# Attention and a mixture of experts on one core: the second expert layer with high and low weights in one 512-column matmul

**Profiler page.** One profiled execution on the slowest core, in us unless ns is written; L12 is line 12 of the kernel. 1 busy time (PEld: TensorE's weight loads), 2 busy tenths in 40 slices (PEclk: granted clock), 3 DMA queues, 4 the chain that ended last, 5 costly groups with the idle time before them and its releaser, 6 DMA issues. The chain is left out here.

```text
span 909.8 us, 22499 instructions
## 1 busy us (share of the span) xinstructions
PE 770.1 (85%) x5931; PEld 649.5 (71%) x5932; DVE 622.8 (68%) x1520; ACT 390.1 (43%) x715; POOL 574.0 (63%) x815
## 2 busy tenths in 40 slices
PE   6999996999996449888989887989588889879886
PEld 5678885878885338766877776978367778767775
DVE  6998999899998758655655654363465656556554
ACT  3555664576666204333333433143133333334331
POOL 5664776788884056666576566366766666665663
PEclk9999997999997559999999999799789999999998
DMA  7887773488885124444344443343533343333330
GB/s 227 251 250 240 237 228 114 137 269 266 267 275 192 53 60 134 131 147 157 118 148 156 142 133 119 112 140 76 159 106 111 106 129 108 97 115 116 96 107 2
DMA packets 82200, 137.20 MB, mean 151 GB/s; under 512 B 10075, under 2 KB 55140, under 8 KB 82032
## 3 DMA queue, kind: packets, MB, share of 16 engines
q0 software_dynamic: 23104, 68.43, 24.9%
q1 hardware_dynamic: 59056, 68.26, 23.9%
HBM read 94.56 MB, written 47.59 MB: 156 GB/s over the span
## 5 line engine op out<-in xcount | busy, mean ns | idle before, releaser
L680 PE MATMUL psum<-work,w1T_high 128*128 128x256 f16 x1248 | 227.4, 285 | 53.5 <-ACT work L1067 36.6
L1059 ACT ACTIVATE work<-psum,slots 128x256 f32<-128x256 f32 x312 | 130.2, 471 | 309.4 <-PE psum L680 233.0
L703 PE MATMUL psum<-w2T_high,slots 128*128 x1248 | 214.7, 277 | 6.2 <-issue 5.1
L680 PEld LDWEIGHTS psum<-work,w1T_high 128*128 x1248 | 124.0, 102 | 85.9 <-issue 67.2
L680 PE MATMUL psum<-work,w1T_low 128*128 128x256 f16 x624 | 177.6, 285 | 3.5 <-issue 3.5
L703 PE MATMUL psum<-w2T_low,slots 128*128 x624 | 172.4, 276 | 1.7 <-issue 1.7
L952 DVE CAST slots<-work 128x512 f16<-128x512 f32 x156 | 71.0, 455 | 138.4 <-ACT work L1059 114.8
L703 PEld LDWEIGHTS psum<-w2T_high,slots 128*128 128x128 f16 x1248 | 119.6, 99 | 23.2 <-issue 9.2
L561 PE MATMUL psum<-slots,work 128*128 (+1 forms) x512 | 124.0, 392 | 7.4 <-ACT slots L991 6.8
L540 POOL DMA_INDIRECT rows_second<-slots x78 | 82.3, 1055 | 66.0 <-issue 35.6
L968 DVE SCALAR_TENSOR_TENSOR slots<-psum,slots 128x256 f32<-128x256 f32 x156 | 68.2, 478 | 78.5 <-remote 63.9
(11 more groups left out here) (126 smaller groups left out, 1125.2 us busy)
## 6 DMA issues: line engine op xcount, KB each, us to landing
work<-in_ctx SPq DMA_DIRECT2D x96, 256.0 KB, 3.5
rows_first<-slots SPq DMA_DIRECT2D x32, 514.0 KB, 3.9
slots<-in_x SPq DMA_DIRECT2D x32, 256.0 KB, 3.8
work<-in_L_ffn_w SPq DMA_DIRECT2D x32, 256.0 KB, 3.2
work<-in_x SPq DMA_DIRECT2D x32, 256.0 KB, 3.1
slots<-rows_first,slots POOLq DMA_INDIRECT x86
rows_second<-slots POOLq DMA_INDIRECT x78
slots<-rows_second,slots POOLq DMA_INDIRECT x78
```

Of the source, the lines that this page charges most:

```text
L680: mm = pe.matmul(h, w1T[pw][:, f, c, bass.ds(e * P, P)], xT[r2][:, (px * HC + c) * GROUP:(px * HC + c + 1) * GROUP], start=(c == 0 and px ...
L703: mm = pe.matmul(y, act16[r2][pa][:, f * GROUP + s * P:f * GROUP + (s + 1) * P], w2T[pw][:, f, bass.ds(e * DIM, DIM)], start=(f == 0 and p ...
L1059: last = act.activation(act32[r2][:, f * GROUP:(f + 1) * GROUP], psum[:, 2 + 2 * r2 + f // 2, (f % 2) * GROUP:(f % 2 + 1) * GROUP], ACT.Ge ...
```

**Timings so far.**

- time, median of 3 runs: 859.92 us (854.1 to 860.61)
- span of the profiled execution: 909.8 us
- TensorE busy: 770.1 us (85%)
- TensorE weight loads: 649.5 us (71%)
- VectorE busy: 622.8 us (68%)
- GpSimd busy: 574.0 us (63%)
- ScalarE busy: 390.1 us (43%)
- L703, second layer, all matmuls: 214.7 + 172.4 us, 1872 matmuls
- L968, its result added: 68.2 us, 156 additions

**Reference program.**

```python
logits = jnp.einsum('th,eh->te', x, router_w)
topk_logits, topk_idx = jax.lax.top_k(logits, 2)
probs = jax.nn.softmax(topk_logits, axis=-1)
...
hmid = jnp.einsum('th,efh->etf', x, w1) + b1[:, None, :]      # 256 -> 512
hmid = jax.nn.gelu(hmid, approximate=False)
y = jnp.einsum('etf,ehf->eth', hmid, w2) + b2[:, None, :]     # 512 -> 256
out = jnp.einsum('eth,te->th', y, combine)
```

**Change tried.** The low and high weights of the second layer move into one tensor, so that one access pattern reaches both. For every 128 hidden numbers and 128 rows, two matmuls take the place of three: the high activations meet the high and the low weights in one matmul of 512 columns, into the two halves of a PSUM bank, and the low activations meet the high weights in one of 256 columns, into the first half. A bank now holds one 128-row half of a group instead of a whole group, so both banks are used by every group. VectorE adds the two halves of a bank to the rows in two passes, each of two operations, and the semaphore `x_sum` counts halves of groups instead of groups.

```diff
--- before.py
+++ after.py
@@ -152,7 +152,8 @@
         slots = sb("slots", [P, BATCH * ROW])
         slots3 = slots[:].rearrange("p (b w) -> p b w", w=ROW)
         w1T = [sb(f"w1T_{p}", [P, FC, HC, EXPERTS * P], F16) for p in ("high", "low")]
-        w2T = [sb(f"w2T_{p}", [P, FC, EXPERTS * DIM], F16) for p in ("high", "low")]
+        w2T_both = sb("w2T_both", [P, 2, FC, EXPERTS * DIM], F16)
+        w2T = [w2T_both[:, p] for p in range(2)]
         smax = sb("smax", [P, 3, 2 * DIM])
         sums = smax[:, 1:3, :]
         ssum = sums[:, 0, :]
@@ -344,6 +345,7 @@
         x_low = sem("x_low")
         x_y = sem("x_y")
         x_bias = sem("x_bias")
+        x_part = sem("x_part")
         x_sum = sem("x_sum")
         ALL = ROUNDS * GROUPS
         LIST_BANK = (4, 1)
@@ -534,7 +536,7 @@
                 if live(i, k, L_G2, ALL):
                     g, r = i + k - L_G2, (k - L_G2) % LANES
                     first = round_of(i, k, L_G2, rnd) == 0
-                    wait_apart(pool, x_sum, g + 1)
+                    wait_apart(pool, x_sum, g * 2 + 2)
                     for s in range(SUB):
                         rows = row_buf[r * SUB + s] if first else row_buf[r * SUB + s][:, X2:X2 + DIM]
                         pool.indirect_dma_start(table[1] if first else out_rows, bass.IndirectOffsetOnAxis(ap=ring_idx[:, r * 4 + 2 + s:r * 4 + 3 + s], axis=0), rows, None,
@@ -695,13 +697,14 @@
                     g, r2 = i + k - L_G2, (k - L_G2) % 2
                     e = pe.value_load(owner_i[0:1, bass.ds(g, 1)], min_val=0, max_val=EXPERTS - 1)
                     pe.wait_ge(x_low, g * 2 + 2)
-                    after(pe, x_sum, g - 1)
                     for s in range(SUB):
-                        y = psum[:, 6 + r2, s * DIM:(s + 1) * DIM]
+                        after(pe, x_sum, g * 2 + s - 1)
                         for f in range(FC):
-                            for pa, pw in ((0, 0), (1, 0), (0, 1)):
-                                mm = pe.matmul(y, act16[r2][pa][:, f * GROUP + s * P:f * GROUP + (s + 1) * P],
-                                               w2T[pw][:, f, bass.ds(e * DIM, DIM)], start=(f == 0 and pa == 0 and pw == 0), stop=(f == FC - 1 and pw == 1))
+                            act_at = slice(f * GROUP + s * P, f * GROUP + (s + 1) * P)
+                            pe.matmul(psum[:, 6 + s, :], act16[r2][0][:, act_at], w2T_both[:, :, f, bass.ds(e * DIM, DIM)], start=(f == 0), stop=False,
+                                      skip_group_check=True)
+                            mm = pe.matmul(psum[:, 6 + s, 0:DIM], act16[r2][1][:, act_at], w2T[0][:, f, bass.ds(e * DIM, DIM)], start=False, stop=(f == FC - 1),
+                                           skip_group_check=True)
                     mm.then_inc(x_y, 1)
                 if is_step(i, k, LIST_STEP):
                     list_tokens(1)
@@ -965,9 +968,13 @@
                     dve.wait_ge(x_y, g + 1)
                     for s in range(SUB):
                         rows = row_buf[r * SUB + s]
-                        last = dve.scalar_tensor_tensor(rows[:, X2:X2 + DIM], psum[:, 6 + r2, s * DIM:(s + 1) * DIM], rows[:, PR + now:PR + now + 1],
-                                                        rows[:, X2:X2 + DIM], ALU.mult, ALU.add)
-                    last.then_inc(x_sum, 1)
+                        dve.scalar_tensor_tensor(rows[:, X2:X2 + DIM], psum[:, 6 + s, DIM:2 * DIM], rows[:, PR + now:PR + now + 1],
+                                                 rows[:, X2:X2 + DIM], ALU.mult, ALU.add).then_inc(x_part, 1)
+                    for s in range(SUB):
+                        rows = row_buf[r * SUB + s]
+                        dve.wait_ge(x_part, g * 2 + s + 1)
+                        dve.scalar_tensor_tensor(rows[:, X2:X2 + DIM], psum[:, 6 + s, 0:DIM], rows[:, PR + now:PR + now + 1],
+                                                 rows[:, X2:X2 + DIM], ALU.mult, ALU.add).then_inc(x_sum, 1)
 
                 if is_step(i, k, 0):
                     dve.wait_ge(r_tiles, 1)
```

**Predicted.** The prediction took each expert-stage group's length to be shared between TensorE and GpSimd. About 2 us saved on TensorE and 4 us added on VectorE made a net of about +2 us, hence 862 us, range 848 to 878.

**After the run.** Change in run time: +0.78%.

The changed kernel takes 866.65 us (median of 12 runs, 863.46 to 868.95), the kernel before beside it 860.34 us (12 runs). The ratio is 1.0078, 95% interval 1.006 to 1.0097: slower by 6.3 us.

What follows compares the result with a forecast made beforehand.

Steps and rivals of the forecast that it cites:

- Who paces the groups: Expert stage: TensorE and GpSimd (6.41 us a group) share a group's length, so a small TensorE gain is not fully collected.
- The saving on TensorE: Second layer, 8 of 24 matmuls removed per group: 0 to 0.05 us saved per group, 0 to 4 us in all.
- The net: Whole kernel: -2 us on TensorE and +4 us on VectorE make about +2 us.
- The cost on VectorE: Two more additions per group, 75 us, mostly hidden; where stores wait for the sum, about 7 us at most, 3 likelier.
- The idle time of VectorE: Expert stage: 63.8 us idle before these additions in the stretch, so most of the added work hides.
- The banks: PSUM banks no longer alternate by group; TensorE waited for this VectorE line once, 0.7 us, with 2 to 3 us between.
- The way to the other side: Second layer: each removed matmul sheds 0.02 us, 12 us in all, about 848 us; faster by over 1% had chance 0.2.

Runs made afterwards that it cites:

- the second trace: The kernel before, unedited, run and traced once more: 861.27 us in one run, with a traced execution that spans 859.5 us.

**Why the prediction was right, and which of its terms were off.**

I had forecast 862 us (848 to 878), a little slower; 866.65 us was measured, a ratio of 1.0078 (1.006 to 1.0097) to the kernel before. Range and side held, but the range was 30 us wide and would have held a gain of 1.4% as well as a loss of 2%. The sum of terms behind it was less good, and that 862 us came near was in part luck.

**The main cause.** The change is slower by 6.3 us because of the second pass of additions on VectorE, in a kernel whose two PSUM banks each serve every group. With that second pass alone taken out of the change, which leaves the products of high activations and low weights out of the sum, the time fell from 866.65 to 858.49 us (ratio to the kernel before 0.9983, 0.9959 to 1.0006). The second pass and the shared banks together, with the old 256-column matmuls, made a ratio of 1.0070 and so nearly the whole cost; the second pass with alternating banks made 1.0026, the shared banks with one pass 1.0014. Whether the two are worth more together than in sum is not shown: 1.0070 (1.0044 to 1.0096) against 1.0040 for the sum, whose two parts have intervals of about 0.3% each way.

**Who paces the groups.** I said that TensorE and GpSimd share the length of a group. In the steady stretch it is GpSimd alone, at 6.3 us. In the kernel before, one more copy of 0.33 us on GpSimd in each group cost 21 us (879.37 us, ratio 1.0236); two more matmuls of 256 columns a group cost nothing (856.28 us, ratio 0.9967). So no saving on TensorE could have shown there. I had read 6.41 us for a group on GpSimd, with no wait on another engine, and did not add up TensorE's own work of a group, 2.6 + 2.6 + 0.6 us, beside it. That 6.41 us lay near the steady 6.3 us by luck: it was read at the turn between the rounds, in an execution 50 us too long whose groups of the first round followed each other after 7.1 us.

**The saving on TensorE, 0 to 4 us: 0.02 us a group, and hidden.** The columns are the same, 768 for each 128 hidden numbers and 128 rows, and both forms take 0.32 to 0.33 us for them. Over a whole group the change saves 0.02 us (2.499 against 2.519 us from the first matmul's start to the last's), 1.6 us in 78 groups, and GpSimd's pace hides it in the steady stretch. The forecast of 0 to 0.05 us a group was right, but the net counted 2 us of it as gained. The kernel with each 512-column matmul split into two of 256 agrees within its interval (864.80 us). The weight loads saved, 64 us of busy time (645.3 to 581.1), lay under the matmuls.

**The cost on VectorE, 3 us likelier and 7 at most: too small, and in another place.** The net was to be +2 us, from -2 and +4 (the text gave 3 us as likelier and the sum took 4), and was +6.3. I priced it by the waits of GpSimd's stores in the first round, 7 of them with 22.5 us in all. Those came from the execution that was 50 us too long; the second trace of the kernel before has a single one, of 9.4 us, at the turn. The idle time of VectorE that was to hide the additions, 63.8 us, was for 53.3 us such disturbance too ("remote"), but 40.8 us before the same additions in the second trace bear it out. The first round takes 188.8 us for 30 groups instead of 188.9; the additions hide there in full, since GpSimd does not wait. They show where work is serial. At the turn of the rounds the next loads need the last stores, and that stretch grew from 70.7 to 73.3 us in the traced executions; every kernel with the second pass had 72.3 to 73.3 us there, every other 69.2 to 71.9, in single executions.

**The banks: dismissed too early.** I argued that TensorE had waited for these additions only once, for 0.7 us. That was read from a kernel with alternating banks, whose waits cannot tell what happens without them. With shared banks TensorE waits for the sums at the turn (10.0 us in one wait, mostly in place of a wait for rows) and in the tail (1.8 us). The tail grew from 27.0 to 28.9 us; every kernel with shared banks had 27.8 to 29.5 us, every other 26.9 to 27.4. But sharing with one pass of additions cost nothing clear of zero: 861.48 us, ratio 1.0014 (0.9985 to 1.0043), with narrow matmuls, and 858.49 us with wide ones.

**The second round, +3.4 us in the traces.** Its period went from 6.353 to 6.458 us a group. The same trace's GpSimd operations account for that: the four indirect transfers a group rose from a mean of 1.037 to 1.050 us, the copy of the indices from 0.359 to 0.417 us, in sum 4 x 0.013 + 0.058 = 0.11 us. They grow with what VectorE runs at that moment (told in the last section). But the change without the second pass, which is not slower than the kernel before, has 6.433 us in its traced execution, which at 863.63 us was itself 5 us above that kernel's median. So I leave open how much of this part belongs to the change and how much to the execution that was traced.

**The way to the other side** that I named, a fixed 0.02 us saved per matmul removed and 848 us, did not come about: the trace shows 0.0025 us saved per matmul removed, and GpSimd's pace would have hidden more in the steady stretch.

**What to carry to other kernels.**

Before pricing a saving, find the engine whose operations follow each other without a wait on another, here GpSimd at 6.3 us a group; lengthening one engine by a few tenths of a microsecond at a time settles it in two runs. Fewer, wider matmuls save next to nothing when the columns stay and the weight loads are already covered (here 0.02 us a group). Work moved to an engine with idle time was free here in the steady stretch of the first round; what it cost showed at the turn and the end, where the same change had also taken away the second buffer. And a wait read from a trace 50 us longer than the runs is no price: the kernel traced again had one such wait instead of seven.

**What the runs showed of the hardware.**

**GpSimd's operations are longer beside some of VectorE's.** I sorted the GpSimd operations of the second round, in the trace of the change, by the VectorE operation that overlapped each most. The copy of the indices took 0.205 us on average with none (2 of them), 0.205 us beside the additions of L976 that read PSUM and SBUF (2), 0.322 us beside the cast of L955 (13), and 0.565 us beside the subtraction of L957, whose two inputs are in SBUF (15). An indirect load took 0.980 us with none (3), 0.988 beside an addition of L971 (12), 1.108 beside L957 (19), and 1.132 beside the bias addition of L944, again with two SBUF inputs (30). So, as far as these few overlaps show, the additions that the change brings in do not themselves lengthen GpSimd's operations; that they move the others against them is my reading, not tested.

The Trainium skill, page "SBUF — State Buffer", section "Who interferes with whom", says that a VectorE instruction with two SBUF inputs contends with a GpSimd instruction that reads SBUF, and that one with at most one SBUF input outside VectorE's two-port modes does not. The numbers of the last paragraph agree for L957, L944 and L971. What makes the copies beside the cast longer, 0.322 us, no run here tells.

**A longer TensorE stage made the kernel slightly faster.** With two more matmuls a group the copy of the indices took 0.272 us on average in the second round instead of 0.359, and the period fell from 6.353 to 6.260 us. Over all 10 runs the ratio was 0.9967 (0.9939 to 0.9994). The traced execution was one of the fastest of its kernel (852.66 us, median 856.28), so its numbers show more than the typical gain. A shift between the engines may thus give some 2 us, a third of the change's whole cost.

**Work inside a gap is free.** Between the start of the index copy and the first indirect load lie 1.23 us on average on GpSimd in the first round with a second copy in between, and 1.19 us without it; leaving that copy out changed the time by a ratio of 0.9978 (0.9953 to 1.0002).
